# Moving GpSimd's four indirect stores of a sequence to the head of a pipeline turn

## What was changed

The function that issues the stores is entered under the first step of a turn, `norm`, and no longer under `mix`. GpSimd thus waits for the slots, makes a small add and issues the four stores at the head of the turn, behind the product with dt that ends the turn before (L1374) and ahead of the growth product. All else is the same: the rows, their slots, the semaphores and the other engines' programs.

```diff
                         out=slots_dram, out_offset=bass.IndirectOffsetOnAxis(ap=slot_i[:, s.par, j:j + 1], axis=0),
                         in_=x3[:, s.par, j], in_offset=None).then_inc(scattered[s.par], 16)
 
-            return {"mix": scatter}
+            return {"norm": scatter}
```

## The computation

```python
x = _layernorm(x + _L0_attn_ref(x, ...))
x = _layernorm(x + _L0_ffn_ref(x, ...))
x = _layernorm(x + _L1_attn_ref(x, ...))   # the mixer
x = _layernorm(x + _L1_ffn_ref(x, ...))    # one expert per token

# in _L1_attn_ref, by chunks of 64 tokens:
L = jnp.clip(jnp.cumsum(la_ch, axis=2), -20.0, 0.0)
...
cum_scaled = jnp.cumsum(jnp.exp(-L_st) * v_ch, axis=2)   # the growth product, then the prefix sum
chunk_out = jnp.exp(L_st) * cum_scaled
...
carries = jnp.cumsum(shifted, axis=1) * jnp.exp(ncd)
final = chunk_out + carries[:, :, None, :] * jnp.exp(L)  # the add of the carries
```

## Baseline

| | |
|---|---|
| median of 3 runs | 1191.37 us |
| the profiled execution's own time | 1192.23 us |
| its span in the trace | 1190.4 us |
| TensorE (PE) busy | 981.7 us, 82% |
| VectorE (DVE) busy | 803.9 us, 68% |
| ScalarE (ACT) busy | 545.1 us, 46% |
| GpSimd (POOL) busy | 525.8 us, 44% |

### One profiled run, no edit

How to read it: one execution, slowest core, us unless ns; L and a number is a source line. 1 busy time by engine, 2 the same in 40 slices (tenths; PEclk the granted TensorE clock), 3 DMA queues, 4 the chain that set the end, 5 groups by cost and what they waited for, 6 DMA issues and landing times. The chain is left out here.

```text
span 1190.4 us, 17777 instructions
## 1 busy us (share of the span) xinstructions
PE 981.7 (82%) x5212; PEld 766.8 (64%) x5213; DVE 803.9 (68%) x1852; ACT 545.1 (46%) x775; POOL 525.8 (44%) x490
## 2 busy tenths in 40 slices
PE   2699889979897998996377988787538899999996
PEld 2466677757676776775233544455438899999996
DVE  4667786868788686874479899998424455545554
ACT  2455545454544555451165655554214344444441
POOL 2164536272634436272246677899511222222222
PEclk9899999989999999998578988887759999999999
DMA  7100000000000000000440000000146511111110
GB/s 240 24 1 15 1 16 1 15 1 6 8 5 11 0 15 0 15 1 0 144 145 1 0 1 18 18 18 23 45 140 203 174 34 35 35 35 34 35 35 5
DMA packets 31284, 46.17 MB, mean 39 GB/s; under 512 B 4925, under 2 KB 25022, under 8 KB 30976
## 3 DMA queue, kind: packets, MB, share of 16 engines
q1 hardware_dynamic: 21632, 31.48, 9.0%
q0 software_dynamic: 3408, 8.43, 1.9%
q10 hardware_dynamic: 6192, 5.68, 1.9%
HBM read 34.39 MB, written 11.05 MB: 38 GB/s over the span
## 5 line engine op out<-in xcount | busy, mean ns | idle before, releaser
L2081 PE MATMUL moe_hidden<-l_buffers,xres 128*128 128x128 f32 x1248 | 150.1, 280 | 0.5 <-ACT xres L2012 0.5
L2081 PEld LDWEIGHTS moe_hidden<-l_buffers,xres 128*128 128x128 f32 x1248 | 146.7, 197 | 0.9 <-ACT xres L2012 0.9
L2090 PE MATMUL moe_out<-l_buffers 128*128 x624 | 141.0, 379 | 0.0
L2090 PEld LDWEIGHTS moe_out<-l_buffers 128*128 128x128 f32 x624 | 115.6, 190 | 14.2
L1780 PE MATMUL l_bank<-l_buffers 128*128 128x512 f32 x192 | 102.1, 683 | 18.2 <-DVE l_buffers L1594 6.7
L2018 ACT ACTIVATE l_buffers<-l_buffers 128x1024 f32<-128x1024 f32 x39 | 41.2, 1057 | 159.4 <-DVE l_buffers L2036 159.4
L508 POOL TENSOR_TENSOR l_buffers<-l_buffers 128x512 f32<-128x512 f32 x32 | 76.8, 2401 | 81.2 <-DVE l_buffers L832 80.9
L1982 POOL TENSOR_TENSOR l_buffers<-l_buffers 128x1 f32<-128x1 f32 x39 | 22.2, 568 | 188.0 <-DVE l_buffers L2052 188.0
L742 DVE SCALAR_TENSOR_TENSOR l_buffers<-l_bank,l_buffers 128x511 f32<-128x511 f32 (+2 forms) x120 | 89.1, 748 | 20.6 <-ACT l_buffers L579 17.7
L1780 PEld LDWEIGHTS l_bank<-l_buffers 128*128 128x128 f32 x192 | 41.1, 222 | 67.7 <-issue 53.6
L2012 ACT COPY xres<-l_buffers 128x2048 f32 x39 | 73.8, 1891 | 18.3 <-issue 17.7
(11 more groups left out here) (271 smaller groups left out, 2321.3 us busy)
## 6 DMA issues: line engine op xcount, KB each, us to landing
l_buffers<-in_w SPq DMA_DIRECT2D x16, 1024.0 KB, 6.3
l_buffers<-slots ACTq DMA_DIRECT2D x39, 129.0 KB, 2.2
xres<-in_x SPq DMA_DIRECT2D x1, 3584.0 KB, 16.1
l_buffers<-in_w_in SPq DMA_DIRECT2D x1, 1160.0 KB, 8.4
l_buffers<-in_tables SPq DMA_DIRECT2D x1, 1032.0 KB, 6.5
l_buffers<-l_buffers SPq DMA_DIRECT2D x8, 128.0 KB, 2.2
l_split<-l_own_hi SPq DMA_DIRECT2D x8, 128.0 KB
l_split<-l_own_lo SPq DMA_DIRECT2D x8, 128.0 KB
```

Of the source, the lines that this page charges most:

```text
L2081: ins = mm(hidden_t[s.par][:, f * P:(f + 1) * P], w1_now[:, s.par, k * FF + f * P:k * FF + (f + 1) * P], x_t[:, s.par, k], start=(k == 0), ...
L2090: ins = mm(outs[s.par][:, 0:D], h_t[:, s.par, f], weights[:, bass.ds(e * EXPERT_COLS + (KD * FF + f * D), D)], start=(f == 0), stop=(f == ...
```

## On the chip

New time over old: 1.0153, so slower.

The changed kernel takes 1210.09 us (median of 4 runs, 1208.31 to 1212.18) against 1191.55 us before (4 runs). The ratio is 1.0153, with a 95% interval of 1.0132 to 1.0174: it is slower, by about 18.5 us, and by more than the forecast range allowed.

What follows compares the result with a forecast made beforehand. The prediction took the mixer's loop of GpSimd and VectorE waiting for each other to set the turn: 20 us at the worst, 11 back, 9 lost, about 7 with the loop not rigid everywhere, so 1198 us, range 1189 to 1207.

Steps and rivals of the forecast that it cites:

- The growth product comes about 4 us later in each of five turns: GpSimd's growth product (L1382) behind the stores, 6.0 - 2.0 = 4 us later; five turns, 20 us at the worst.
- The return that was forecast for quicker stores: GpSimd's scatters, issued away from the scan, run some 0.5 us quicker each turn.
- VectorE waits for all of that delay at the prefix sum: VectorE's prefix sum (L1638) starts when the growth product ends, so it waits for all of the 4 us.
- About 11 us are given back: Sooner add and rotation 1.5 us in four turns, last norm 2.7 us, quicker scatters 0.5 us a turn: 11 us back.
- the sum: The forecast's account of gains: rotation no longer holds up VectorE's small variance operation, say 1.5 us in four turns.
- The return itself: Add and rotation follow the product 2.7 us sooner, freeing VectorE's small variance operation: say 1.5 us in four turns.
- The last turn's norm gains about 2.7 us: GpSimd's norm in the last turn gains about 2.7 us, part of the 11 us given back.
- The rival: GpSimd's own sum of work sets the turn; each turn shortens a microsecond or so, 1186 us; faster was given 0.12.

## Looking back

### Why the direction was right and the size wrong

The change moved GpSimd's four indirect stores from between the growth product and the add of the carries to the head of the turn, ahead of the product. The kernel became slower by 18.5 us (1191.55 to 1210.09 us). The prediction was 1198 us, in a range of 1189 to 1207.

The cause is a loop that runs once a turn through GpSimd's growth product, VectorE's prefix sum, routing choices, taps and variance, GpSimd's norm and back, and it grew in two places. GpSimd starts the product 3.4 us later behind the multiplication that ends the turn before (8.44 us instead of 5.07, mean of five turns). And VectorE's part, which should have become shorter, became longer: the add of the carries, which no store delays any more, now runs while VectorE makes its routing choices, and three operations of these on 32 elements, 0.2 us each in the kernel before, last until GpSimd's operation ends (1.66, 1.21 and 0.99 us). The late product was in the forecast; the held-up choices were not, and they are the main cause of the 18.5 us: with the stores left at the head and only the add held back until the choices were made, the kernel took 1194.84 us, 0.31% over the kernel before instead of 1.53%, though its product came as late as in the changed kernel. About 14.5 of the 18.5 us were gone, 3.3 of them in a turn in which the kernel before pays for held-up choices too.

Point by point:

- *The growth product comes about 4 us later in each of five turns, 20 us at the worst.* This was the right mechanism, somewhat too large: 3.4 us, so 17 us over five turns. At the head the four stores and the small add take 5.4 us (708.58 to 713.97 in the first such turn) and not 6.0, because none of them is drawn out by the prefix sum. The return that was forecast for quicker stores, 0.5 us a turn, is in this: over the five turns they were busy 19.9 us and not 25.7, 1.2 us a turn less.
- *VectorE waits for all of that delay at the prefix sum.* It waits 2.7 us a turn instead of 0.44; so 2.3 of the 3.4 us are waited there, not all.
- *About 11 us are given back, 6 of them in four turns because the add and the rotation follow the product sooner and a small variance operation of VectorE is no longer held up.* (The operation meant is the negation of the mean, right ahead of the variance.) This is the step that failed. The add did come sooner, 5.68 us behind the product instead of 8.76. But the stores between product and add had, unnoticed, kept the add out of VectorE's choices: in each of the five turns with stores of the kernel before it started after the three operations, and in the one turn before them, without stores, they had taken 1.64, 1.21 and 0.99 us. With the stores gone from there the choices with the copy behind them take 4.03 us instead of 1.24. That small operation was freed in three of the four turns (0.17 us), but this gained nothing. The rotation comes only 0.9 us sooner behind the product, since it waits 2 us for VectorE's shuffle, which follows the choices, and the norm starts 19.43 us behind the product, 1 us later than the 18.47 of before, where the sum had it 1.5 us sooner: 4 us lost over four turns in place of 6 us gained.
- *The return itself was real, but not in this order.* With the add held back behind the choices, the norm starts 16.87 us behind the product, 1.6 us sooner than before, near the 1.5 us of the sum. That the sizes agree is in part luck: in the kernel before the negation of the mean took 2.05, 0.70 and 0.47 us in three of these turns against 0.17 free, a delay of 2.7 us in all and not 6; in another turn it was the copy behind the choices that was held up (2.51 us and not 0.18). So the swing between what was counted and what came is about 2.6 us a turn (19.43 - 16.87).
- *The last turn's norm gains about 2.7 us.* It gained nothing: it started 14.16 us behind the product, 13.80 before, as it waited 4.08 us for VectorE, whose choices were held up there too. With the add held back it started 11.97 us behind.
- *The rival, that GpSimd's own work sets the turn and filling its idle time shortens it to 1186 us.* Most of the idle time in front of the product was filled (15.8 us to 5.8 over eight products), and as much and more came back as a wait in front of the add (31.0 us over eight, 14.5 before).

The accounts close within a microsecond. Five later products (5 x 3.4 = 17 us) and four norms that are 1 us later make 21 us; the last store is issued 20.8 us later (it ends at 896.14 us instead of 875.34). Behind it the experts took some 3 us less than before (312.2 us instead of 315.1 to the end of the span); why stays open.

How the 18.5 us divide is settled only roughly, as the two costs act on one loop. With the product late and the choices free (the add held back) the kernel lost 3.8 us. The same wait also freed the choices of the turn ahead of the first stores, which are held up in the kernel before too, and that hides another 3.3 us; so the late product costs about 7 us, after what the sooner norms give back. With the choices held up and the product 0.8 us late (two stores at the head and two between product and add) the kernel lost about 10 us, 1201.48 against 1191.02 us, of which the late product may be up to 4.

### What to carry to other kernels

Work that seems to delay an operation may also keep it apart from another engine's work: before moving it, list what the other engine runs at the new time, and look for small operations beside long ones on GpSimd: here those with two operands in SBUF, but some with one operand as well. A turn of the old kernel in which the work happens to be missing, such as the one ahead of the first stores here, can show what comes without it. Filling an engine's idle time gains nothing when the operation behind the gap feeds the engine that sets the pace. Where an order in time protects something, it is worth stating as a wait of its own: here a wait for the choices, added to the changed kernel, brought back about 14.5 us of it.

### What the runs showed of the hardware

A VectorE operation that needs 0.19 us took 1.67 us beside a GpSimd addition, and ended within 0.1 us of it, while reductions that read one operand kept their 0.19 us beside the same addition. One operand alone is no safe sign: a VectorE operation with a scalar on 16 elements, 0.17 us elsewhere, took 2.20 us beside GpSimd's growth product, and ended within 0.1 us of it, where the stores stood behind the add; the negation of the mean on 4 elements took 2.05 us and a copy of 8 elements 2.51 us in the kernel before. In the other order the stores on GpSimd pay: indirect stores issued in the prefix sum took 1.61 to 2.88 us in the kernel before, and at the head of the turn none of those in the five shared turns took over 1.21 us.
